# Minima of two row tiles moved from the start to the tail of the first stage

### What does this kernel compute?

```
h = relu(layernorm(x))
deg = adj.sum(axis=1); dis = (deg + 1e-8) ** -0.5
x = x + (dis[:, None] * adj * dis[None, :]) @ h @ W.T + b
h = relu(layernorm(x))
q, k, v = h @ Wq.T + bq, h @ Wk.T + bk, h @ Wv.T + bv
a = where(mask, q @ k.T / 16, 0)
scores = (a + 2 * adj) * where(mask, 1, -1e6)     # mask: same graph
x = x + (softmax(scores) * mask) @ v
```

### What was edited?

The off-mask minima and exponentials of row tiles 0 and 2 leave the beginning. Their rows are loaded then for the sums alone, and are loaded again behind row 31, for `least_first`, `least_second` and `exp_row` between sweeps 59 and 61. The first eight PSUM banks are copied to `aggT` by ScalarE (`gather_first`) instead of VectorE. Split 1 is done in two parts like split 0. The lists of the loads, of GpSimd, ScalarE and VectorE up to about sweep 27 have another order, VectorE's `split_weights` goes from before split 60 to after split 61, and TensorE's `fold` from after sweep 59 to after sweep 61.

Changed lines, without GpSimd's list and the renumbered waits (a line with "..." stands for lines left out):

```diff
@@ line 47 @@
-EXP_ORDER = (0, 2, 4, 6, 8, 10, 12, 15, 14, 16, 18, 20, 22, 24, 26, 28, 30)
+LATE = (0, 2)
+EXP_ORDER = (4, 6, 8, 10, 12, 15, 14, 16, 18, 20, 22, 24, 26, 28, 30, 0, 2)
@@ line 64 @@
+FIRST_READ = 8
...
+LOWS = [r for r in EXP_ORDER if r % 2 == 0]
@@ line 454 @@
-                    sp.wait_ge(exp_done, EXP_ORDER.index(r - 4) + 1)
+                    if r - 4 in LATE:
+                        sp.wait_ge(rowsum_done, r - 3)
+                        sp.wait_ge(rowsum_upper, 1)
+                    else:
+                        sp.wait_ge(exp_done, EXP_ORDER.index(r - 4) + 1)
@@ line 463 @@
+
+            def load_again(r):
+
+                sp.wait_ge(exp_done, EXP_ORDER.index(r + TILES - 4) + 1)
+                sp.dma_start(row_of(r)[:, :], adj[rows_of(tile_of(r)), :]).then_inc(row_loaded[r // 2], 16)
@@ line 492 @@
-                sp.wait_ge(exp_done, len(EXP_ORDER))
...
+                sp.wait_ge(exp_done, EXP_ORDER.index(EARLY) + 1)
@@ line 501 @@
-            load_raw(0); load_row(1); load_raw(1); load_raw(2); load_row(2); load_raw(3); load_row(3); load_x(1)
-            load_raw(4)
-            load_raw(5); load_raw(6); load_row(4); load_raw(7); load_row(5); load_raw(8); load_raw(9)
+            load_raw(0); load_row(1); load_raw(1); load_raw(2); load_raw(3); load_row(2); load_raw(4); load_row(3)
+            load_raw(5); load_raw(6); load_x(1); load_row(4); load_raw(7); load_raw(8); load_row(5); load_raw(9)
...
-            load_biases(); load_raw(10); load_raw(11); load_row(7); load_x(2); load_raw(12); load_raw(13)
-            load_row(8); load_raw(14); load_row(9)
-            load_raw(15); load_row(10); load_raw(16); load_raw(17); load_row(11); load_raw(18); load_raw(19)
-            load_x(3)
-            load_raw(20); load_raw(21); load_row(12); load_row(13); load_raw(22); load_raw(23); load_raw(24)
+            load_raw(10); load_raw(11); load_row(7); load_raw(12); load_raw(13); load_x(2); load_row(8)
+            load_raw(14); load_row(9)
+            load_raw(15); load_raw(16); load_row(10); load_row(11); load_raw(17); load_raw(18); load_row(12)
+            load_raw(19); load_biases()
+            load_raw(20); load_x(3); load_raw(21); load_raw(22); load_raw(23); load_row(13); load_raw(24)
@@ line 523 @@
-            load_raw(60); load_raw(61); load_weights(); load_raw(62); load_raw(63)
+            load_again(0); load_raw(60); load_again(2); load_raw(61); load_weights(); load_raw(62); load_raw(63)
@@ line 792 @@
-            split(59); biases_ready(); with_b0(0); split_agg(0)
-            split(61)
+            split(59)
+            split(61); biases_ready(); split_agg(0); with_b0(0)
@@ line 886 @@
-            rowsum(0); graph_rows()
-            split(0, FIRST); split(0, SECOND); scaled(0); rowsum(1); scaled(1)
-            split(2); exp_row(0); rowsum(2); scaled(2); rowsum(3)
-            split(4); scaled(3)
-            split(6); exp_row(2); rowsum(4); rowsum(5); scaled(4)
-            split(8); scaled(5); rowsum(6)
+            def gather_first(v, j0, j1):
+
+                sc, qi = SWEEP[v][1:3]
+                for j in range(j0, j1):
+                    if j == 7:
+                        act.wait_ge(sweep_done, v + 1)
+                    else:
+                        act.wait_ge(unit_done, unit_count(v, j))
+                    lo = CW * sc + QW * (j // 2)
+                    act.activation(aggT[:, j % 2, lo:lo + QW], ps[j][:, :], ACT.Copy).then_inc(first_read, 1)
+
+            graph_rows(); rowsum(0)
+            split(0, FIRST); scaled(0); split(0, SECOND); rowsum(1); scaled(1)
+            split(2); gather_first(1, 0, 8); rowsum(2)
+            split(4); scaled(2); rowsum(3)
+            split(6); scaled(3); rowsum(4)
+            split(8); scaled(4); rowsum(5); scaled(5); rowsum(6)
...
-            split(16); rowsum(10); rowsum(11); scaled(10)
-            split(18); scaled(11)
-            split(20); exp_row(10); rowsum(12); rowsum(13)
-            split(22); scaled(12); scaled(13)
-            split(24); exp_row(12); rowsum(14); scaled(14); rowsum(15)
-            split(26); scaled(15)
+            split(16); rowsum(10); rowsum(11)
+            split(18); scaled(10); rowsum(12)
+            split(20); scaled(11); exp_row(10)
+            split(22); scaled(12); rowsum(13)
+            split(24); scaled(13); rowsum(14); exp_row(12); scaled(14)
+            split(26); rowsum(15); scaled(15)
@@ line 917 @@
-            split(60); split_agg(0); split_weights()
+            split(60); exp_row(0)
+            exp_row(2)
+            act.wait_ge(exp_done, len(EXP_ORDER))
+            split_agg(0); split_weights()
@@ line 1120 @@
-                dve.wait_ge(rowsum_done, r + 1)
-                if r == 0:
-                    dve.wait_ge(rowsum_upper, 1)
+                if r in LATE:
+                    dve.wait_ge(row_loaded[r // 2], 16 * (TILES // 4 + r // 2))
+                else:
+                    dve.wait_ge(rowsum_done, r + 1)
...
-                dve.wait_ge(masked, t + 1)
+                dve.wait_ge(masked, LOWS.index(r) + 1)
@@ line 1149 @@
+                if qi == 2:
+                    dve.wait_ge(first_read, FIRST_READ)
@@ line 1235 @@
-            moments(0); upper_sum(0); graphs(); fast_flag()
-            split(0, FIRST, 1); upper_sum(1); split(0, SECOND, 2); least_first(0); least_second(0)
-            split(1)
-            split(2); gather(1, 0, 8)
-            split(3); least_first(2); gather(3, 0, 3)
-            split(4); gather(3, 3, 8); least_second(2); moments(1)
-            split(5)
+            graphs(); fast_flag(); moments(0); upper_sum(0)
+            split(0, FIRST, 1); split(0, SECOND, 2); upper_sum(1)
+            split(1, FIRST, 1); split(1, SECOND, 2)
+            split(2)
+            split(3); gather(3, 0, 4)
+            split(4); gather(3, 4, 8)
+            split(5); moments(1)
...
-            split(7); least_first(4); gather(7, 0, 3); least_second(4); gather(7, 3, 8)
-            split(8)
-            split(9); least_first(6)
-            split(10)
-            split(11); least_second(6)
-            split(12); moments(2)
-            split(13); gather(11, 0, 8)
-            split(14); least_first(8); least_second(8)
-            split(15)
-            split(16); gather(15, 0, 2); least_first(10); gather(15, 2, 8)
+            split(7)
+            split(8); gather(7, 0, 8)
+            split(9); least_first(4); least_second(4)
+            split(10); least_first(6)
+            split(11); least_second(6); moments(2)
+            split(12)
+            split(13); gather(11, 0, 8); least_first(8)
+            split(14); least_second(8)
+            split(15); gather(15, 0, 2)
+            split(16); least_first(10); gather(15, 2, 8)
...
-            split(18); moments(3)
-            split(19)
+            split(18)
+            split(19); moments(3)
...
-            split(21); gather(19, 0, 8); least_first(12); least_second(12)
+            split(21); gather(19, 0, 8); least_first(12)
...
-            split(24); least_first(14); gather(23, 0, 8)
+            split(24); least_second(12); least_first(14); gather(23, 0, 8)
@@ line 1295 @@
-            split(59); gather_tail(0); gather_tail(1); split_weights(); gather_tail(2)
-            split(60)
-            split(61); gather_tail(3)
-            split(62)
-            split(63); split_M(); gather_tail(4); gather_tail(5); residual(0); hidden_moments(0)
+            split(59); gather_tail(0); least_first(0); gather_tail(1); least_second(0); least_first(2); gather_tail(2)
+            split(60); least_second(2)
+            split(61); gather_tail(3); split_weights()
+            split(62); gather_tail(4)
+            split(63); gather_tail(5); split_M(); residual(0); hidden_moments(0)
@@ line 1573 @@
-                if qi:
-                    pe.wait_ge(acc_done, 8 * (qi - 1) + j + 1)
+                if qi == 1:
+                    pe.wait_ge(first_read, j + 1)
+                elif qi:
+                    pe.wait_ge(acc_done, 8 * (qi - 1) + j + 1 - FIRST_READ)
@@ line 1586 @@
-                    if v == 0:
-                        pe.wait_ge(lo_dve, h + 1)
+                    if v < 2:
+                        pe.wait_ge(lo_dve, 2 * v + h + 1)
@@ line 1664 @@
-                if c == 3:
+                if c == 5:
...
-                if c == 5:
```

More of the change, by code:

```diff
@@ L66 @@
 SUPERS = 2 * (len(GS) - 1)
-ACC_END = 8 * SUPERS + 2 * NQ
+FIRST_READ = 8
+ACC_ALL = 8 * SUPERS - FIRST_READ
+ACC_END = ACC_ALL + 2 * NQ
+LOWS = [r for r in EXP_ORDER if r % 2 == 0]
 LAST_USE = {SWEEP[v][0]: v for v in range(TAIL)}
@@ L75, in hi_rank @@
 def hi_rank(w):
-    return sum(hi_on_pool(i) == hi_on_pool(w) for i in range(w + 1)) + (not hi_on_pool(w))
+    return sum(hi_on_pool(i) == hi_on_pool(w) for i in range(w + 1)) + 1
 def raw_count(w):
@@ L278, in gnn_kernel @@
         unit_done = sem("unit_done")
+        first_read = sem("first_read")
         acc_done = sem("acc_done")
@@ L396, in wait_lo @@
```

(26 more changed lines are left out.)

### Where does the old version spend its time?

One profiled execution on the slowest core, in us unless ns is written; L12 is line 12 of the kernel. 1 busy time (PEld: TensorE's weight loads), 2 busy tenths in 40 slices (PEclk: granted clock), 3 DMA queues, 4 the chain that ended last, 5 costly groups with the idle time before them and its releaser, 6 DMA issues.

```text
span 709.6 us, 10088 instructions
## 1 busy us (share of the span) xinstructions
PE 672.7 (95%) x3733; PEld 579.2 (82%) x3733; DVE 585.2 (82%) x977; ACT 437.6 (62%) x492; POOL 276.8 (39%) x382
## 2 busy tenths in 40 slices
PE   1798699999999999999999999989999999999997
PEld 0577588788888888888888999988988988988987
DVE  4999997999999999899997678867677676676674
ACT  4768787867796877968620466646455545445543
POOL 5548463666557446475350565560000000000000
PEclk9999899999999999999999999999999999999999
DMA  8999999999999999999741122343465555565520
GB/s 320 425 421 413 411 416 385 364 406 349 416 417 411 391 420 373 410 426 379 244 147 35 41 75 91 110 157 105 178 218 183 193 183 171 181 208 160 175 82 18
DMA packets 43150, 186.48 MB, mean 263 GB/s; under 512 B 3895, under 2 KB 23512, under 8 KB 27608
## 3 DMA queue, kind: packets, MB, share of 16 engines
q1 hardware_dynamic: 43096, 185.78, 68.4%
HBM read 179.47 MB, written 6.29 MB: 262 GB/s over the span
## 4 chain that ended last, share of the span: by engine, by line
PE 80%; DVE 11%; DMA 4%; issue 2%; ACT 1%; POOL 1%; SPq 0%; DVEq 0%; POOLq 0%; ACTq 0%
PE ps L421 25%; PE ps L422 24%; PE ps L423 24%; PE ps L1789 4%; DVE alo L1075 3%; DMA row<-in_adj_dram 2%; DMA raw<-in_adjT_dram 2%; DVE aggT L1160 1%; DVE mn L1131 1%; DVE aggT L1162 1%; DVE mnb L1136 1%; DVE Wlo L1178 1%; PE ps L1660 1%; PE ps L1698 1%; ACT row L825 1%
## 5 line engine op out<-in xcount | busy, mean ns | idle before, releaser
L421 PE MATMUL ps<-ahi,Ghi 128*128 128x512 f32 x512 | 203.2, 397 | 26.4 <-POOL Glo L688 15.0
L422 PE MATMUL ps<-alo,Ghi 128*128 128x512 f32 x512 | 202.0, 395 | 0.0
L423 PE MATMUL ps<-ahi,Glo 128*128 128x512 f32 x512 | 201.7, 394 | 0.0
L1075 DVE TENSOR_TENSOR alo<-raw,ahi 128x2048 fp32r<-128x2048 f32 (+1 forms) x65 | 162.2, 2524 | 5.5 <-ACT ahi L840 3.5
L421 PEld LDWEIGHTS ps<-ahi,Ghi 128*128 128x128 f32 x512 | 97.9, 191 | 49.3 <-POOL Glo L688 15.1
L825 ACT ACTIVATE row<-row 128x4096 f32<-128x4096 f32 (+1 forms) x32 | 112.3, 3512 | 8.2 <-DMA row<-in_adj_dram 8.2
L423 PEld LDWEIGHTS ps<-ahi,Glo 128*128 128x128 f32 x512 | 97.8, 191 | 20.9
L422 PEld LDWEIGHTS ps<-alo,Ghi 128*128 128x128 f32 x512 | 97.9, 191 | 20.0
L696 POOL CAST ahi<-raw 128x2048 fp32r<-128x2048 f32 x32 | 69.9, 2185 | 54.2 <-PE ps L423 47.8
L840 ACT ACTIVATE ahi<-raw 128x2048 fp32r<-128x2048 f32 (+1 forms) x33 | 61.2, 1858 | 31.8 <-PE ps L423 28.5
L832 ACT ACTIVATE row<-row,nboff 128x4096 f32<-128x4096 f32 (+1 forms) x17 | 61.6, 3623 | 26.1 <-DVE nboff L1138 23.1
(11 more groups left out here) (165 smaller groups left out, 1309.2 us busy)
## 6 DMA issues: line engine op xcount, KB each, us to landing
row<-in_adj_dram SPq DMA_DIRECT2D x30, 2048.0 KB, 11.7
raw<-in_adjT_dram SPq DMA_DIRECT2D x56, 1024.0 KB, 8.9
adjr<-in_adj_dram SPq DMA_DIRECT2D x16, 1024.0 KB, 5.6
offr<-in_adj_dram SPq DMA_DIRECT2D x15, 1024.0 KB, 5.1
raw<-in_adjT_dram SPq DMA_DIRECT2D x16, 512.0 KB, 7.2
xg<-in_x_dram SPq DMA_DIRECT2D x16, 256.0 KB, 7.6
row<-in_adj_dram SPq DMA_DIRECT2D x4, 1024.0 KB, 11.6
xa<-in_x_dram SPq DMA_DIRECT2D x4, 512.0 KB, 4.0
```

The source lines that it names most:

```text
L421: e.matmul(o, lh, rh, start=first, stop=False)
L422: e.matmul(o, lh, rl, start=False, stop=False)
L423: return e.matmul(o, ll, rh, start=False, stop=last)
L1075: dve.tensor_tensor(alo[w % RAWS][:, part], raw[w % RAWS][:, part], ahi[w % RING_A][:, part].bitcast(F32), ALU.subtract).then_inc(lo_dve, 1)
```

### How fast was the old version?

| what | before |
|---|---|
| time, median of 3 runs | 712.09 us (711.35 to 713.7) |
| time of the profiled execution | 711.44 us |
| its span | 709.6 us |
| TensorE busy | 672.7 us (95%) |
| VectorE busy | 585.2 us (82%) |
| ScalarE busy | 437.6 us (62%) |
| GpSimd busy | 276.8 us (39%) |
| DMA, bytes moved | 186.48 MB |
| mean granted TensorE clock | 0.987 |

### What happened to the run time?

The kernel now needs 0.85% more time.

| what | before | after |
|---|---|---|
| time, median | 711.35 us (5 runs, 709.72 to 713.7) | 717.05 us (5 runs, 715.15 to 717.82) |
| ratio | | 1.0085, 95% interval 1.006 to 1.011 |
| time of the profiled execution | 711.44 us | 715.9 us |
| its span | 709.6 us | 714.1 us |
| bytes moved by DMA | 186.48 MB | 190.67 MB |

The account below looks back on a forecast made before the run. The first stage was taken as TensorE's, held up early by late VectorE work. From 712.1 us, minus 10 early, plus 5 in the tail, gave about 707; predicted 706.5 us, 8 in 10 between 700 and 714.5.

Parts of the forecast that it names:

- The strongest way to the other side: Whole kernel slower (0.17): full DMA with 4 MB more keeps all but 3 us of early gain, tail costs 8: 717 us.
- the 5 in the sum: Tail of the first stage: the net cost, put at 4 to 7 us, entered the total as plus 5 us.
- the time that the sum starts from: Whole kernel before the change: taken as 712.1 us, from which gain and cost were counted.
- The holes at the beginning are VectorE's: First stage, 20 to 100 us: 15 us off VectorE against holes of 9 closes most of them, gaining about 10 us.
- A full DMA may keep 2 or 3 us of the gain: Early first stage: DMA full at 412 GB/s, a sweep needs 380 GB/s, so it may keep 2 or 3 us.
- The weights end about 7 us after sweep 61: Tail: moved minima put 10 us on VectorE before split 62; weights end some 7 us after sweep 61, fold waits.
- Net cost of the tail 4 to 7 us: Tail: the late weights cost time, only 0.62 us of old waiting and 1.6 us of slow clock go; net 4 to 7 us.
- the sentence on the other side: Whole kernel, slower case (0.17): tail costs 8 us with its slow clock, all but 3 us of early gain kept, 717 us.
- 4 MB more of loads: Loads: 4 MB more at a full DMA, named in the slower case (0.17) that ends at 717 us.
- Weights that run faster with less of GpSimd would give 703 us: Tail: if the weights run faster with GpSimd less busy, the kernel takes 703 us instead of about 707.

### Why was the prediction wrong?

The time was predicted at 706.5 us, 8 in 10 between 700 and 714.5, and faster with a chance of 0.70. Measured were 717.05 us against 711.35, 0.8% slower. The strongest way to the other side that the prediction named (most of the early gain kept back, 8 us lost in the tail with its slow clock, 717 us) is near what came. That its total is right to 0.1 us is in part luck: the early gain was 4.2 us and not 3, the tail lost 10.2 us and not 8, and no run shows that the full DMA kept the gain back.

The forecast was 10.5 us too low. By the profiled executions 5.8 us of that is early gain that did not stay (4.2 us instead of 10), and 5.2 us is the tail (10.2 us instead of the 5 in the sum); the kernel before came 0.7 us below the time that the sum starts from.

The main cause of the outcome: in the tail of the first stage, the minima and exponentials of row tiles 0 and 2 stand ahead of the split of the weights, and the fold on TensorE waits for the weights. TensorE stands 6.33 us after sweep 61 and then does the fold and the first residual (small products of the weights, and of the finished columns with them) mostly at half its clock, 11.85 us instead of 6.6. With this late work cut to 32 columns and all else in place, loads included, the kernel took 703.06 us. With all of the work, but sweep 62 run ahead of the fold so that it fills the wait, it took 708.36 us. Both are faster than the 711.33 us of the kernel before. Of the 10.2 us that the tail lost about 2 are the work, by the profiled executions, and about 8 its order (46.4 us from sweep 59 to the first transposes in the changed kernel, 38.2 with sweep 62 ahead, 36.1 before the change).

Point by point:

- **The holes at the beginning are VectorE's, and 15 us less work there closes most of them; about 10 us gained.** The gain was there, but did not last: at sweep 10 TensorE was 10.0 us ahead, at sweep 17 only 4.3 us. This step failed. Of the two holes, only the one of 5.49 us before sweep 8 closed. At sweep 5, 3.43 us of waiting for VectorE became 3.19 us of waiting for GpSimd's low half of the features of row 3, and a new hole of 2.64 us with its slow clock opened before sweep 11, for the same of row 7. The prediction counted VectorE's work alone and did not follow what the change's new order does to the other operand. In the kernel before, the low half of row 3 was done 8.7 us ahead of its sweep (46.72 against 55.45 us). The change put it behind split 5 in GpSimd's list, and it came at 53.21 us. Three of GpSimd's steps there took 3.60, 2.04 and 2.89 us, beside work of VectorE, where most of the same form took 1.90, 0.19 and 0.74. Row sum 7 stood behind the exponential of row 4, which waited 2.71 us for the minimum that the change had moved behind split 9. Putting the features of row 3 first gave 716.54 us, and adding row 7's sum 719.01 us: no gain, since the first swap made split 5 late in turn, and behind the second ScalarE stood for a transfer. The hole before sweep 11 with its slow clock makes 4.5 of the 5.8 us lost between sweeps 10 and 17; the rest is waits for VectorE (0.67 and 1.35 us, against 1.08 before).
- **A full DMA may keep 2 or 3 us of the gain.** It was full (422 GB/s from 60 to 80 us, against 412), and TensorE worked all 20 us of that stretch. (A sweep needs a piece of 1.05 MB and half a row tile of 2.10 MB, which is 385 GB/s and not 380, and changes nothing here.) A row transfer was seen as the limit once, with row sum 7 moved forward: ScalarE stood 2.04 us for it. No run shows the DMA as what took the 5.8 us between sweeps 10 and 17, and none rules out a share.
- **The weights end about 7 us after sweep 61, and the fold waits for them.** Right: 6.33 us.
- **Net cost of the tail 4 to 7 us.** This step failed too: it was 10.2 us. The slow clock behind the new wait was left out of the sum, and stood only in the sentence on the other side. Behind waits of 3.4 and 5.5 us it had cost 1.8 and 2.2 us in the kernel before (sweeps of 7.2 and 7.6 us instead of 5.4); behind 6.33 us it cost 5.25 us. With 26 products put into the wait, which change nothing but the clock, the kernel took 711.43 us instead of 717.05. Why the clock stays low longer here is open, and it does not always: in three other kernels with the same 6.3 us wait fold and residual took 2.5, 4.9 and 5.5 us more than at the full clock.
- **4 MB more of loads.** The tail has room for them: without them the kernel took 715.99 us and the wait before the fold was still 6.3 us.
- **Weights that run faster with less of GpSimd would give 703 us.** They did not, since GpSimd was not less busy there. The three low halves took 7.56 us, 2.5 us each, while GpSimd worked, and each ended about 0.55 us behind an instruction of GpSimd (372.94, 375.72 and 378.02 against 372.39, 375.17 and 377.47). The fourth of the same size took 0.68 us, at 377.94, just when GpSimd had ended. The Trainium skill, "SBUF — State Buffer", section "Who interferes with whom", says that an instruction of VectorE with two inputs in SBUF contends with one of GpSimd that reads SBUF. The trace agrees, with 2.5 against 0.68 us, and so does the kernel before: its first low half, ahead of GpSimd's work, took 0.69 us and the next two 2.89 us each. From the three durations an estimate of 3 x (2.52 - 0.68), some 5.5 us of the 6.33 us of waiting, hangs on GpSimd's work at that moment; it was not tried.

So 4.2 us gained at the beginning, 10.2 us lost in the tail: 6.0 us, against a measured 5.7 between the medians. The first of the two varies from execution to execution: in the five kernels with the same work up to sweep 59 the gain there was 3.2, 4.2, 4.5, 5.9 and 6.0 us, and these differ mainly in how long the clock was low behind the wait before sweep 5 (6.8 us in the first, 3.4 in the next two, not at all in the last two).

### What carries over to other kernels?

Before work is moved off an engine to close a hole, look at when the other operands of the same instruction come, and in the new order of the lists, not in the old: here a gain of 10 us was down to 4 us seven sweeps later, because the new lists made other operands late. Work put into a tail is priced by what stands behind it in the list, not by its own time: put what nobody waits for behind what somebody waits for, or give the waiting engine its independent work first (708.36 against 717.05 us with the same work). And a wait of TensorE costs what it stands and then what the next work loses at half clock: behind 6.3 us of standing between 2.5 and 5.5 us more in four kernels here, behind 3.2 us between next to nothing and 3 us in five.

### What was not expected of the hardware?

- After the 6.33 us wait the granted clock stayed at 0.50 for over 10 us, although TensorE was busy nearly 2 us of every 2. After the wait of 3.19 us in the same kernel, with a full sweep behind, it was back within about 4 us: from 54 to 56 us it was 0.50, from 58 to 60 us 1.00.
- The same wait does not give the same slow clock. Behind 6.3 us of standing, fold and residual took 9.1 us in the kernel without the second loads, where the clock was back 3 us into them and fell once more, and 12.1 us in the one with both early swaps. Behind the 3.2 us before sweep 5, sweep 5 took 5.6 us in two kernels, 7.2 in two and 8.4 in one, with the same work.
- The clock also fell behind the fold where TensorE had hardly stood. The fold ends with 20 products of one column (about 2.3 us). Behind them the clock was 0.50 from 376 to 378 us in the kernel with the thin late work, which had no wait, and 0.58 from 370 to 372 us in the kernel before, where only 0.62 us of waiting preceded. It did not fall behind the fold where the 26 products or sweep 62 stood ahead of it; but in the kernel with the thin late work a full sweep stood directly ahead too, so what decides it stays open.
- GpSimd's cast of 128x2048, 1.9 us in most cases, took 3.60 us at 42.41 and 3.87 us at 63.63 in the changed kernel, each beside VectorE's work of two inputs or copies. The first stands on the path to the features of row 3, and its 1.7 us more are half of the hole before sweep 5.
